# One-hots all on the vector engine, and the last halvings in SBUF: an edit of a graph-attention stage

## The chip, the core and the metric

The kernel runs on one core of a Trainium2 chip. The metric is device time in microseconds of one execution. Engines are named as in the profile: PE is TensorE, DVE VectorE, ACT ScalarE, POOL GpSimd, SP SyncE.

## The reference

A tower of three layers on (128, 128, 64): a convolutional tokenizer, an attention block and a graph layer. The graph layer is the one at hand. For 262,144 edges (src, dst) among 16,384 nodes, plus one loop per node, it does

```python
h = (x_flat @ W_gat).reshape(M, HEADS, NUM_EXPERTS)          # M = 16384, 4 x 4
e = leaky_relu(a_src[src] + a_dst[dst], 0.2)
ee = exp(e - segment_max(e, dst)[dst])
alpha = ee / (segment_sum(ee, dst)[dst] + 1e-16)
agg = segment_sum(h[src] * alpha[:, :, None], dst)
```

and then layer norm, a choice of two of four experts per node, and the experts' two-layer networks. What has to be fetched for each edge is the row of its source node: 16 values of `h` and 4 scores `a_src`, 20 floats.

## The kernel before, in words

The kernel runs in four stages: the tokenizer, beside which DVE sorts the edges by destination; attention; the graph stage (`graph`); and a last stage that gathers one row per node and mixes the experts (`mix_experts`).

**How edges lie.** Sorted edges lie 2048 to a partition. A column is 128 edges, one of each partition. `graph` takes them in 32 chunks of 64 columns (`CW`). The rows of the sources come in two ways. In chunks 0 to 2 all 64 columns, in chunks 3 to 31 the first 40 (`DMAC`), are gathered by POOL: `gather` (L1289) issues one indirect DMA per column (L1295) into `gathered`, one buffer for even and one for odd chunks, and SP copies a full buffer into its place in `ring` (`serve`, L1261 to L1271). Ahead of chunk 3's gathers POOL issues 128 scatters (L1305). The other 24 columns (`PEC`) of chunks 3 to 31 are looked up by matmul.

**The lookup by matmul.** All 16,384 rows of 16 values lie in SBUF in two planes (upper and lower part of each float), ordered so that row 512 m + r of the table stands at partition r mod 128, block r div 128 and columns 16 m to 16 m + 15. One slot, or batch, is two columns (`BT`); a chunk has 12 (`NB`), the stage 348. In a slot:
- a DMA on ACT's queue has already spread the sources' low bits over all partitions (`source_rows`, L1448);
- the one-hots compare them with each partition's row numbers, one per block k of four: DVE makes k = 0 and 1 (`make_hot`, L1655, instructions on L1664), ACT makes k = 2 and 3 as relu(1 - (x - r) squared) (`make_hot`, L1451, L1457 and L1460);
- PE (`gather_rows`, L1381) multiplies one-hots and table: 16 matmuls 128x128 by 128x512 into one of two PSUM buffers `rows_ps`. The result is for each edge 32 candidate rows of 16 values;
- DVE (`pick`, L1667) picks one of the 32 by the upper bits of the source: five halvings in PSUM, each a copy_predicated whose mask is one bit (`window_bits`, L1661), of 512, 256, 128, 64 and 32 elements (L1679), and a copy of the last 16 values of each column into `picked_rows` (L1681). That copy frees the PSUM buffer for PE.

After a chunk's last slot `place` (L1683) writes its 24 columns into `ring`: a multiply by the attention vector, a copy, and a reduce for the 4 scores (L1688, L1689, L1691).

**The scans.** DVE takes one chunk of the ring after another through a segmented softmax sum: `spread` (L1693), `score` (L1703, which waits for the ring's DMA and for `place`), `maximum`, `exponents`, `weigh` (L1735), and `sums` in four pieces. ACT computes the exponentials (L1482) and stores the results. `weigh` frees the chunk's place in the ring (`chunk_used`), for which `serve` of the chunk eight later (`RING`) waits. A table by slot (`scan_slots`, L1104) says in which slot each piece runs: scan 0 in chunk 7, then one scan per chunk, two in chunks 11, 15, 19, 23 and 27. After the last slot scans 30 and 31 remain. The experts' matmuls (PE L1369 and L1378), Gelus (ACT L1470) and bias sums (DVE L1653) are dealt out over the slots by `expert_step`.

**The order** is that of each engine's program. DVE in slot t makes the one-hots of t (waiting until PE is through with t - 2), picks t - 2, then does the slot's scan pieces and expert sum. PE in slot t waits for both engines' one-hots and for the pick of t - 2.

Of the kernel before, what the change touches and what calls it, by code (L numbers as in the profile page):

```python
# [10 lines left out]
ALU = mybir.AluOpType  # L11
# [23 lines left out]
KS = 4  # L35
# [1044 lines left out]
RING = 8  # L1080
# [43 lines left out]
def graph(nc, d, keys, cur, end_i, count, planes):  # L1124

    ctx = ExitStack()
    with ctx:
# [19 lines left out]
        picked = n.sb("picked_rows", [128, PEC, 16])  # L1147
        scored = n.sb("picked_scores", [128, PEC, 16])
# [7 lines left out]
        base = n.sb("rows_before", [128, 128])  # L1156
        part = n.sb("ranks_in_row", [128, 2, 128])
# [3 lines left out]
        endf = n.sb("end_float", [128, 128])  # L1161
        startf = n.sb("start_float", [128, 128])
        none = n.sb("no_edges", [128, 128])
        near = [n.sb(f"near_squared{i}", [128, 2, 128 * BT]) for i in range(2)]
# [156 lines left out]
        def _(pe):  # L1321
# [59 lines left out]
            def gather_rows(c, b):  # L1381
# [3 lines left out]
                pe.wait_ge(S("hot_near"), at + 1)  # L1385
                after(pe, S("picked"), at - 1)
# [14 lines left out]
            pe.wait_ge(S("picked"), batch(CHUNKS, 0))  # L1401
# [11 lines left out]
        def _(act):  # L1413
# [30 lines left out]
            def rows_of_sources(c):  # L1444

                after(act, S("hot_ready"), batch(c - 2, NB))
                after(act, S("hot_near"), batch(c - 2, NB))
                act.dma_start(src_row[c % 2][:, :], d["src_rows"][c * CW + DMAC:(c + 1) * CW, :].rearrange("f e -> (f e)").unsqueeze(0).broadcast_to([128, PEC * 128]))\  # L1448
                   .then_inc(S(f"src_in{c % 2}"), 16)

            def make_hot(c, b):  # L1451

                after(act, S("rows_ps"), batch(c, b) - 1)
                act.wait_ge(S(f"src_in{c % 2}"), 16 * ((c - ALL_DMA) // 2) + 16)
                after(act, S("hot_near"), batch(c, b) - 1)
                for k in range(2):
                    m = act.activation(near[b % 2][:, k, :], src_row[c % 2][:, 128 * BT * b:128 * BT * (b + 1)], ACT.Square, bias=lo_of[:, 1, 2 + k:3 + k])  # L1457
                m.then_inc(S("near"), 1)
                act.wait_ge(S("near"), batch(c, b) + 1)
                act.activation(pick_hot[b % 2][:, 2:4, :], near[b % 2][:, :, :], ACT.Relu, scale=-1.0, bias=one_col[:, :]).then_inc(S("hot_near"), 1)  # L1460
# [43 lines left out]

            rows_of_sources(ALL_DMA)
            rows_of_sources(ALL_DMA + 1)
            make_hot(ALL_DMA, 0)
            for c in range(ALL_DMA, CHUNKS):
                for b in range(NB):
                    at = batch(c, b)  # L1510
                    if b == NB - 1:
                        if c + 1 < CHUNKS:
                            make_hot(c + 1, 0)
                        if c + 2 < CHUNKS:
                            rows_of_sources(c + 2)
                    else:
                        make_hot(c, b + 1)
                    scan_steps(at)
                    q = expert_step(at)
                    if q is not None:  # L1520
                        experts(q // 8, q % 8)
                        if q % 8 == 0 and q:
                            store_y(q // 8 - 1)
# [597 lines left out]
```

## Time and profile before

| | us |
|---|---|
| median of 3 runs | 3906.92 |
| lowest, highest | 3900.62, 3912.79 |
| the profiled execution | 3902.04 |
| its span, first to last instruction | 3900.2 |
| PE busy | 3053.0 (78%) |
| DVE busy | 2801.8 (72%) |
| POOL busy | 2610.5 (67%) |
| ACT busy | 1878.2 (48%) |

The span holds one core's instructions. Busy shares are averages over four stages with different limits. The graph stage with its lookups by matmul lies between about 1980 and 3650 us; the last stage follows. On POOL a gather's busy time is the instruction alone, and the time from its end to the next start is called issue.

### The profile page before, as it was taken

The page shows a single profiled execution, that of the slowest core. Times are in us where ns is not written, and L with a number is a line of the kernel's source. Part 1 is how long each engine was busy: PE and PEld are TensorE (multiplying, and loading weights), DVE is VectorE, ACT ScalarE, POOL GpSimd, SP SyncE. Part 2 cuts the span into 40 slices and gives each one's busy share as a digit, 9 for nine tenths or more (in the row PEclk, how much of TensorE's full clock was granted, in tenths as well). Part 3 has the DMA queues.
Part 4 walks back from the last instruction along what each step waited for, and adds up shares of the span by engine and source line. Part 5 has one row for each costly group of instructions (what it writes and reads, how often), then busy time and mean ns, then how long its engine had stood idle before and what let it go on. Part 6 is the DMA issues. An engine that isn't in the chain of part 4 may idle for free. (4 is left out here: it accounts for less than half of the span.)

```text
span 3900.2 us, 45561 instructions
## 1 busy us (share of the span) xinstructions
PE 3053.0 (78%) x14002; PEld 2376.9 (61%) x14002; DVE 2801.8 (72%) x6306; ACT 1878.2 (48%) x5233; POOL 2610.5 (67%) x2312
## 2 busy tenths in 40 slices
PE   5899898989548888826889999999999999796000
PEld 4677676767437666624468777777777777575000
DVE  5798686767526565538966788888888878687267
ACT  3666766565425555506744444444544444342012
POOL 3577777777425454447767777777777777777584
PEclk9999999999768888858899999999999999898555
DMA  2000000011011111031111223333233323232632
GB/s 89 9 22 28 19 22 19 22 30 28 27 34 37 34 36 32 21 80 28 15 62 48 67 68 84 82 83 85 65 91 83 92 52 85 64 80 46 125 117 74
DMA packets 189696, 213.17 MB, mean 55 GB/s; under 512 B 127364, under 2 KB 158675, under 8 KB 181939
## 3 DMA queue, kind: packets, MB, share of 16 engines
q10 hardware_dynamic: 23328, 121.12, 8.7%
q1 hardware_dynamic: 114386, 73.40, 7.3%
q0 software_dynamic: 51776, 16.27, 5.2%
q8 instruction: 84, 1.38, 0.1%
q14 instruction: 122, 1.00, 0.1%
HBM read 120.45 MB, written 70.01 MB: 49 GB/s over the span
## 5 line engine op out<-in xcount | busy, mean ns | idle before, releaser
L1295 POOL DMA_INDIRECT gathered<-scratch_node_src,gather_index x1352 | 1325.8, 981 | 426.6 <-issue 411.9
L1390 PE MATMUL rows_ps<-table_plane,window_hot 128*128 128x512 f32 x5568 | 1347.7, 400 | 100.5 <-DVE picked_rows L1681 83.3
L1390 PEld LDWEIGHTS rows_ps<-table_plane,window_hot 128*128 128x128 f32 x5568 | 1051.1, 191 | 393.2 <-issue 147.5
L303 PE MATMUL conv_out<-conv_in,w_conv 128*128 128x512 f32 x3600 | 901.4, 414 | 177.8 <-DVE conv_in L174 128.2
L303 PEld LDWEIGHTS conv_out<-conv_in,w_conv 128*128 128x128 f32 x3600 | 703.7, 196 | 375.1 <-issue 151.4
L1679 DVE COPY_PREDICATED rows_ps<-window_bits,rows_ps 128x512 f32<-128x512 int32 (+4 forms) x1740 | 637.4, 366 | 49.8 <-PE rows_ps L1390 1.9
L1457 ACT ACTIVATE near_squared<-source_rows,window_rows 128x256 f32<-128x256 f32 x696 | 315.7, 502 | 632.7 <-PE rows_ps L1390 618.2
L206 DVE TENSOR_TENSOR keys<-keys 128x1024 f32<-128x1024 f32 x232 | 332.2, 1473 | 40.5 <-DMA keys<-keys 37.6
L1664 DVE TENSOR_SCALAR window_hot<-source_rows,window_rows 128x256 fp32r<-128x256 f32 x696 | 225.1, 364 | 106.6 <-PE rows_ps L1390 106.2
L1460 ACT ACTIVATE window_hot<-near_squared,one_column 128x512 fp32r<-128x512 f32 x348 | 251.7, 723 | 11.3
L375 ACT ACTIVATE relu<-relu,stat 128x128 f32<-128x128 f32 (+1 forms) x384 | 158.5, 504 | 169.7 <-POOL stat L446 169.7
L201 DVE TENSOR_TENSOR keys<-keys 128x512 f32<-128x512 f32 x220 | 189.5, 922 | 1.4
L1470 ACT ACTIVATE expert_hidden<-expert_hidden_ps,b_expert 128x512 f32<-128x512 f32 x128 | 81.1, 685 | 224.5 <-PE expert_hidden_ps L1369 224.5
L457 POOL TENSOR_TENSOR relu<-relu,ln_gain 128x1024 f32<-128x1024 f32 (+1 forms) x48 | 145.0, 3020 | 64.9 <-ACT relu L375 64.2
L366 ACT ACTIVATE act_dump<-relu,stat 128x128 bf16<-128x128 f32 (+1 forms) x384 | 155.4, 408 | 46.0 <-POOL stat L434 46.0
L2035 POOL DMA_INDIRECT segment_rows<-scratch_edge_state,end_index x128 | 140.4, 1097 | 38.7 <-issue 38.2
L1305 POOL DMA_INDIRECT scratch_dst_at_start<-node_dst_scores,start_index x128 | 126.9, 992 | 53.5 <-issue 42.6
L444 POOL TENSOR_TENSOR stat<-stat,minus_half 128x8 f32<-128x8 f32 x64 | 135.9, 2124 | 5.0
L1753 DVE TENSOR_TENSOR_SCAN state<-rescale_and_weight,state,weighted 128x64 f32<-128x64 f32 x512 | 139.1, 356 | 0.1
L440 POOL TENSOR_TENSOR stat<-stat,inverse_width 128x8 f32<-128x8 f32 x64 | 38.0, 594 | 146.2 <-ACT act_dump L366 145.9
L172 DVE CAST conv_in<-x_raw 128x1536 fp32r<-128x1536 f32 x16 | 15.4, 961 | 163.8 <-POOL x_raw L463 163.8
L1378 PEld LDWEIGHTS expert_out_ps<-w_expert,expert_hidden 128*128 128x128 f32 x1024 | 124.2, 192 | 5.3
(336 smaller groups left out, 4733.8 us busy)
## 6 DMA issues: line engine op xcount, KB each, us to landing
source_rows<-scratch_src_rows ACTq DMA_DIRECT2D x29, 1536.0 KB
scratch_edge_state<-state ACTq DMA_DIRECT2D x32, 768.0 KB
gathered<-scratch_node_src,gather_index POOLq DMA_INDIRECT x1352
scratch_expert_out<-expert_out ACTq DMA_DIRECT2D x16, 1024.0 KB, 4.0
x_raw<-in_x_dram ACTq DMA_DIRECT2D x16, 768.0 KB, 4.2
ring<-gathered SPq DMA_DIRECT2D x29, 400.0 KB, 3.1
scratch_res<-normed ACTq DMA_DIRECT2D x16, 512.0 KB, 2.6
res_group<-scratch_res SPq DMA_DIRECT2D x16, 512.0 KB
```

What stands on the lines that cost most here:

```text
L201: did(nc.vector.tensor_tensor(b[:, up, h], a[:, up, 0], a[:, up, 1], ALU.min if up == h else ALU.max))
L206: did(nc.vector.tensor_tensor(b[:, h], a[:, 0], a[:, 1], ALU.max if h else ALU.min))
L303: m = nc.tensor.matmul(out[:, bank, :].rearrange("p (b j) -> p b j", j=J), wt(a), src[par][:, b, :, dd, kh:kh + J], start=(i == 0 and q == ...
L366: o = act.activation(dump[k][:, b, :], src[:, b, :], ACT.Square, bias=stat[k][:, 1, b:b + 1], accum_out=stat[k][:, 2, b:b + 1])
L375: o = act.activation(src[:, b, :], src[:, b, :], ACT.Identity, scale=stat[k][:, 4, b:b + 1], bias=stat[k][:, 5, b:b + 1])
L457: nc.gpsimd.tensor_tensor(src[:, :, :], src[:, :, :], wide(k, gains[k]), ALU.mult).then_inc(S(f"gain{k}"), 1)
L1295: pool.indirect_dma_start(stage[par][:, f, :], None, d["node_src"], off(ap=idx[par][:, f:f + 1], axis=0))\
L1390: m = mm(gps[b % 2][:, t, :], pick_hot[b % 2][:, k, 128 * t:128 * t + 128], planes[plane][:, k, :, :].rearrange("p h c -> p (h c)"), start ...
L1457: m = act.activation(near[b % 2][:, k, :], src_row[c % 2][:, 128 * BT * b:128 * BT * (b + 1)], ACT.Square, bias=lo_of[:, 1, 2 + k:3 + k])
L1460: act.activation(pick_hot[b % 2][:, 2:4, :], near[b % 2][:, :, :], ACT.Relu, scale=-1.0, bias=one_col[:, :]).then_inc(S("hot_near"), 1)
L1664: m = v.tensor_scalar(pick_hot[b % 2][:, k, :], row_of, lo_of[:, 0, k:k + 1], None, ALU.is_equal)
L1679: v.copy_predicated(rows[:, :, 0:w], mask, rows[:, :, w:2 * w]).then_inc(S("halved"), 1)
```

## The change

Four things are changed, all in `graph`:
- DVE makes the one-hots for all four blocks (`for k in range(KS)`), and ACT's `make_hot` and its tiles go. PE waits for one semaphore fewer.
- DVE halves twice in PSUM, not five times; what is left is a quarter, 128 values per column. ACT copies it into SBUF (`evacuate`), into the tile `quarter_rows`, 24 columns of 128. PE waits for ACT's copy before it refills the buffer.
- `place` runs twice per chunk, on 12 columns each: three halvings in `quarter_rows` (of 768, 384 and 192 elements), then multiply, copy and reduce as before. It stands after the pick of each sixth slot, and waits for ACT's copies.
- To make room in SBUF the ring has 7 chunks, not 8, and five tiles used only ahead of the slots lie inside `quarter_rows`.

The diff, cut to its core:

```diff
-RING = 8
+RING = 7
...
-        picked = n.sb("picked_rows", [128, PEC, 16])
-        scored = n.sb("picked_scores", [128, PEC, 16])
+        quarter = n.sb("quarter_rows", [128, PEC, 128])
+        scored = n.sb("picked_scores", [128, PEC // 2, 16])
...
+        base = quarter[:, 0, :]
+        part = quarter[:, 1:3, :]
+        endf = quarter[:, 3, :]
+        startf = quarter[:, 4, :]
+        none = quarter[:, 5, :]
...
                 pe.wait_ge(S("hot_ready"), at + 1)
-                pe.wait_ge(S("hot_near"), at + 1)
-                after(pe, S("picked"), at - 1)
+                after(pe, S("quarter"), at - 1)
...
-            def make_hot(c, b):
-
-                after(act, S("rows_ps"), batch(c, b) - 1)
-                act.wait_ge(S(f"src_in{c % 2}"), 16 * ((c - ALL_DMA) // 2) + 16)
-                after(act, S("hot_near"), batch(c, b) - 1)
-                for k in range(2):
-                    m = act.activation(near[b % 2][:, k, :], src_row[c % 2][:, 128 * BT * b:128 * BT * (b + 1)], ACT.Square, bias=lo_of[:, 1, 2 + k:3 + k])
-                m.then_inc(S("near"), 1)
-                act.wait_ge(S("near"), batch(c, b) + 1)
-                act.activation(pick_hot[b % 2][:, 2:4, :], near[b % 2][:, :, :], ACT.Relu, scale=-1.0, bias=one_col[:, :]).then_inc(S("hot_near"), 1)
...
+            def evacuate(at):
+
+                c, b = ALL_DMA + at // NB, at % NB
+                act.wait_ge(S("halved"), 2 * at + 2)
+                after(act, S("placed"), 4 * (c - ALL_DMA - 1) + 2 * (b // (NB // 2)) + 2)
+                act.activation(quarter[:, BT * b:BT * (b + 1), :], gps[b % 2][:, :, 0:128], ACT.Copy).then_inc(S("quarter"), 1)
...
                     scan_steps(at)
+                    if at:
+                        evacuate(at - 1)
                     q = expert_step(at)
...
-                for k in range(2):
+                for k in range(KS):
                     m = v.tensor_scalar(pick_hot[b % 2][:, k, :], row_of, lo_of[:, 0, k:k + 1], None, ALU.is_equal)
...
-                for j in range(5):
+                for j in range(2):
                     w = 16 << (4 - j)
...
                     v.copy_predicated(rows[:, :, 0:w], mask, rows[:, :, w:2 * w]).then_inc(S("halved"), 1)
-                dve.wait_ge(S("halved"), 5 * at + 5)
-                v.tensor_copy(picked[:, BT * b:BT * (b + 1), :], rows[:, :, 0:16]).then_inc(S("picked"), 1)
...
+            def place(c, par, half):
...
+                dve.wait_ge(S("quarter"), batch(c, (half + 1) * NB // 2))
+                for j in range(3):
+                    w = 16 << (2 - j)
+                    if j:
+                        dve.wait_ge(S("narrowed"), 3 * done + j)
+                    mask = bits[par][:, 2 - j, n_ * half:n_ * (half + 1)].unsqueeze(2).broadcast_to([128, n_, w])
+                    v.copy_predicated(mine[:, :, 0:w], mask, mine[:, :, w:2 * w]).then_inc(S("narrowed"), 1)
```

Where the instructions stand now is seen at two places. The first is DVE in the stretch of a chunk in which a half is placed and a scan's exponents follow. Before, the slot with the chunk's place:

```order
L1664 TENSOR_SCALAR window_hot<-source_rows,window_rows 128x256 x2
L1679 COPY_PREDICATED rows_ps<-window_bits,rows_ps 128x2x256
L1679 COPY_PREDICATED rows_ps<-window_bits,rows_ps 128x2x128
L1679 COPY_PREDICATED rows_ps<-window_bits,rows_ps 128x2x64
L1679 COPY_PREDICATED rows_ps<-window_bits,rows_ps 128x2x32
L1679 COPY_PREDICATED rows_ps<-window_bits,rows_ps 128x2x16
L1681 COPY picked_rows<-rows_ps 128x32
L1688 TENSOR_TENSOR picked_scores<-picked_rows,source_attention 128x384
L1689 COPY ring<-picked_rows 128x24x16
L1691 TENSOR_REDUCE ring<-picked_scores 128x24x4
```

And now, the slot with the place of half a chunk:

```order
L1654 TENSOR_SCALAR window_hot<-source_rows,window_rows 128x256 x4
L1669 COPY_PREDICATED rows_ps<-window_bits,rows_ps 128x2x256
L1669 COPY_PREDICATED rows_ps<-window_bits,rows_ps 128x2x128
L1684 COPY_PREDICATED quarter_rows<-window_bits,quarter_rows 128x12x64
L1684 COPY_PREDICATED quarter_rows<-window_bits,quarter_rows 128x12x32
L1684 COPY_PREDICATED quarter_rows<-window_bits,quarter_rows 128x12x16
L1686 TENSOR_TENSOR picked_scores<-quarter_rows,source_attention 128x192
L1687 COPY ring<-quarter_rows 128x12x16
L1689 TENSOR_REDUCE ring<-picked_scores 128x12x4
```

Two halvings of a slot stay, four one-hots precede them, and the three others come once per six slots.

The second place is ACT around a scan's exponential. Before (L1457 and L1460 make one-hots, L1482 is the exponential, L1486 keeps the maximum, L1470 is a Gelu):

```order
L1457 ACTIVATE near_squared<-source_rows,window_rows 128x256 x2
L1460 ACTIVATE window_hot<-near_squared,one_column 128x512
L1482 ACT_TABLE_LOAD
L1482 ACTIVATE rescale_and_weight<-exponents 128x512
L1457 ACTIVATE near_squared<-source_rows,window_rows 128x256 x2
L1460 ACTIVATE window_hot<-near_squared,one_column 128x512
L1486 ACTIVATE state<-running_max 128x4x64
```

And now (L1496 is the copy out of PSUM, one per slot):

```order
L1496 ACTIVATE quarter_rows<-rows_ps 128x256 x5
L1468 ACT_TABLE_LOAD
L1468 ACTIVATE rescale_and_weight<-exponents 128x512
L1496 ACTIVATE quarter_rows<-rows_ps 128x256
L1472 ACTIVATE state<-running_max 128x4x64
L1496 ACTIVATE quarter_rows<-rows_ps 128x256 x3
L1456 ACT_TABLE_LOAD
L1456 ACTIVATE expert_hidden<-expert_hidden_ps,b_expert 128x512 x2
```

ACT's copies stand behind the exponential of their slot and ahead of its Gelus. POOL's and SP's instructions stand as they did.

## Rows read from the trace of the kernel before

**Rows 1.** Busy us (and count) of each engine from 2143 to 3300 us.
```profile
2143.00:3300.00 1157.00, 1105.63 (x5034) 869.89 (x5033) 995.87 (x3205) 549.25 (x945) 880.45 (x908) 0.98 0.30 79
```
**Rows 2.** Timeline: start, duration, engine, instruction; POOL's first gather, then around 2500 us.
```profile
2144.89 0.96 POOL L1295 DMA_INDIRECT gathered<-scratch_node_src,gather_index  x1 [0.30 <-issue]
...
2499.67 8.18 PE L1390 MATMUL rows_ps<-table_plane,window_hot 128*128 128x512 f32 x35
...
2500.56 0.62 DVE L1664 TENSOR_SCALAR window_hot<-source_rows,window_rows 128x256 fp32r<-128x256 f32 x2 [0.60 <-PE rows_ps L1390]
2500.97 1.03 POOL L1295 DMA_INDIRECT gathered<-scratch_node_src,gather_index  x1 [0.30 <-issue]
2501.09 1.97 DVE L1679 COPY_PREDICATED rows_ps<-window_bits,rows_ps 128x512 f32<-128x512 int32 x5
...
2502.30 0.95 POOL L1295 DMA_INDIRECT gathered<-scratch_node_src,gather_index  x1 [0.30 <-issue]
```
**Rows 3.** Waits from 3290 to 3420 us: total us, times, longest.
```profile
DVE score_sum L1710 <- DMA ring<-gathered: 21.8, 2, 11.2
```
**Rows 4.** Timeline at the end of the graph stage.
```profile
3622.20 0.95 POOL L1295 DMA_INDIRECT gathered<-scratch_node_src,gather_index  x1 [0.31 <-issue]
...
3627.22 0.68 DVE L1710 TENSOR_TENSOR score_sum<-ring,dst_scores 128x256 f32<-128x256 f32 x1 [28.67 <-DMA ring<-gathered]
...
3656.93 0.97 POOL L2035 DMA_INDIRECT segment_rows<-scratch_edge_state,end_index  x1 [0.47 <-POOL minus_half_each L2027]
```
**Rows 5.** Timeline of DVE in one slot of chunk 27.
```profile
3299.34 0.61 DVE L1664 TENSOR_SCALAR window_hot<-source_rows,window_rows 128x256 fp32r<-128x256 f32 x2
3299.86 1.97 DVE L1679 COPY_PREDICATED rows_ps<-window_bits,rows_ps 128x512 f32<-128x512 int32 x5
3301.87 0.19 DVE L1681 COPY picked_rows<-rows_ps 128x32 f32<-128x32 f32 x1
3301.98 2.57 DVE L1753 TENSOR_TENSOR_SCAN state<-rescale_and_weight,state,weighted 128x64 f32<-128x64 f32 x10
```
**Rows 6.** Groups of DVE by shape, 2206 to 3592 us: busy us, mean ns.
```profile
L1679 DVE COPY_PREDICATED rows_ps<-window_bits,rows_ps 128x512 f32<-128x512 int32 x296 | 202.7, 685 | 1.9 <-PE rows_ps L1390 1.9
...
L1679 DVE COPY_PREDICATED rows_ps<-window_bits,rows_ps 128x256 f32<-128x256 int32 x296 | 126.9, 429 | 10.2
...
L1740 DVE TENSOR_TENSOR weighted<-ring,rescale_and_weight 128x256 f32<-128x256 f32 x124 | 75.9, 675 | 46.9 <-ACT rescale_and_weight L1482 46.9
...
L1688 DVE TENSOR_TENSOR picked_scores<-picked_rows,source_attention 128x384 f32<-128x384 f32 x25 | 13.9, 558 | 0.8
L1691 DVE TENSOR_REDUCE ring<-picked_scores 128x96 f32<-128x384 f32 x25 | 13.6, 543 | 0.0
...
L1733 DVE TENSOR_TENSOR exponents<-exponents,reset 128x256 f32<-128x256 f32 x30 | 12.8, 426 | 3.1
...
L1689 DVE COPY ring<-picked_rows 128x384 f32<-128x384 f32 x25 | 9.0, 361 | 0.0
```
**Rows 7.** ACT's groups from 2300 to 3100 us, and its copies out of PSUM at 1721 us.
```profile
L1457 ACT ACTIVATE near_squared<-source_rows,window_rows 128x256 f32<-128x256 f32 x350 | 158.7, 502 | 309.5 <-PE rows_ps L1390 309.2
L1460 ACT ACTIVATE window_hot<-near_squared,one_column 128x512 fp32r<-128x512 f32 x175 | 126.6, 723 | 5.7
...
L1470 ACT ACTIVATE expert_hidden<-expert_hidden_ps,b_expert 128x512 f32<-128x512 f32 x64 | 40.6, 685 | 101.9 <-PE expert_hidden_ps L1369 101.9
...
L1482 ACT ACT_TABLE_LOAD x14 | 18.0, 1283 | 0.3
...
L1429 ACT ACTIVATE expert_hidden<-rows_ps x4: 597/597/599, 1721.6 to 1724.2; 128x512 f32<-128x512 f32 x4
```
**Rows 8.** Timeline: SP's copy of chunk 7 into the ring, DVE's weighing of scan 0.
```profile
2401.94 0.60 SPq L1271 DMA_DIRECT2D ring<-gathered  x1
...
2207.83 2.45 DVE L1740 TENSOR_TENSOR weighted<-ring,rescale_and_weight 128x256 f32<-128x256 f32 x4 [0.91 <-ACT rescale_and_weight L1482]
```
**Rows 9.** POOL's gathers in three stretches: ns min/median/max, first and last start.
```profile
L1295 POOL DMA_INDIRECT gathered<-scratch_node_src,gather_index x20: 943/947/993, 3598.4 to 3622.2; - x20
...
L1295 POOL DMA_INDIRECT gathered<-scratch_node_src,gather_index x46: 943/947/1153, 2148.7 to 2205.7; - x46
...
L1295 POOL DMA_INDIRECT gathered<-scratch_node_src,gather_index x1087: 941/947/1396, 2205.7 to 3590.9; - x182
```

More of the change, by code:

```diff
@@ L1160, in graph @@
         rows_le = [n.sb(f"rows_not_above{i}", [128, RANKED], F32R) for i in range(2)]
[L1161 to L1164, printed above, removed]
+        base = quarter[:, 0, :]
[3 more added lines that the diff above has]
+        none = quarter[:, 5, :]
         start_i = n.sb("start_index", [128, 128], U32)
@@ L1399, in _ @@
                         experts(q // 8, q % 8)
-            pe.wait_ge(S("picked"), batch(CHUNKS, 0))
+            pe.wait_ge(S("quarter"), batch(CHUNKS, 0))
             pe.wait_ge(S("join_in"), 2)
@@ L1523, in _ @@
                             store_y(q // 8 - 1)
+            evacuate(SLOTS - 1)
             for s in range(CHUNKS - 2, CHUNKS):
@@ L1681, in pick @@
-                v.tensor_copy(picked[:, BT * b:BT * (b + 1), :], rows[:, :, 0:16]).then_inc(S("picked"), 1)
-            def place(c, par):
+            def place(c, par, half):
+                n_ = PEC // 2
+                done = 2 * (c - ALL_DMA) + half
                 k = c % RING
-                own = ring[:, k * CW + DMAC:(k + 1) * CW, :]
-                dve.wait_ge(S("picked"), batch(c, NB))
-                v.tensor_tensor(scored[:, :, :], picked[:, :, :], att[:, :].unsqueeze(1).broadcast_to([128, PEC, 16]), ALU.mult).then_inc(S("scored"), 1)
-                v.tensor_copy(own[:, :, HEADS:], picked[:, :, :]).then_inc(S("placed"), 1)
-                dve.wait_ge(S("scored"), c - (ALL_DMA - 1))
+                own = ring[:, k * CW + DMAC + n_ * half:k * CW + DMAC + n_ * (half + 1), :]
+                mine = quarter[:, n_ * half:n_ * (half + 1), :]
+                dve.wait_ge(S("quarter"), batch(c, (half + 1) * NB // 2))
[5 more added lines that the diff above has]
+                    v.copy_predicated(mine[:, :, 0:w], mask, mine[:, :, w:2 * w]).then_inc(S("narrowed"), 1)
+                dve.wait_ge(S("narrowed"), 3 * done + 3)
+                v.tensor_tensor(scored[:, :, :], mine[:, :, 0:16], att[:, :].unsqueeze(1).broadcast_to([128, n_, 16]), ALU.mult).then_inc(S("scored"), 1)
+                v.tensor_copy(own[:, :, HEADS:], mine[:, :, 0:16]).then_inc(S("placed"), 1)
+                dve.wait_ge(S("scored"), done + 1)
@@ L1764, in picks @@
             def picks(slot):
-                if slot >= 0:
+                if 0 <= slot < SLOTS:
                     c, b = ALL_DMA + slot // NB, slot % NB
                     pick(c, b, c % 2)
-                    if b == NB - 1:
-                        place(c, c % 2)
+                if slot >= 1 and slot % (NB // 2) == 0:
+                    c, b = ALL_DMA + (slot - 1) // NB, (slot - 1) % NB
+                    place(c, c % 2, 2 * b // NB)
             dve.wait_ge(S("starts_cleared"), 64)
@@ L1784, in _ @@
                         experts(q // 8, q % 8)
-            for slot in range(SLOTS - 2, SLOTS):
+            for slot in range(SLOTS - 2, SLOTS + 1):
                 picks(slot)
-                q = expert_step(slot)
+                q = expert_step(slot) if slot < SLOTS else None
                 if q is not None:
```

17 lines of the change are left out of this document (4 added, 13 removed).

## The prediction

> **What bounds the kernel now.** I began with the engines' busy time in the main stretch [rows 1]. In the graph stage, from 2143 to 3300 us, PE is busy 1106 of 1157 us and DVE 996: that looks like a stage set by PE with DVE close behind, and a change that eases DVE looks promising. POOL shows only 880, but its rows must be read with the gap before each: every gather takes 0.95 us and is followed by 0.30 us of issue [rows 2], so POOL, too, is never free. It starts its first gather of this stage at 2144.89 us and its last, the 1160th (29 chunks of 40), at 3622.20 us: 1477.3 us over 1159 steps, 1.275 us each, without a hole.
>
> Then I asked who waits last. Already in chunks 27 and 28, DVE waits 21.8 us in two turns, the longer 11.2, for the DMA that puts gathered rows into the ring [rows 3]. The tail in order of time [rows 4]: last gather issued at 3622.20; first sum of the last scan at 3627.22, before which DVE waited 28.67 us for the ring copy; the next stage's first gather at 3656.93. At that end DVE has nothing left but this chunk. So this stage's end is **the start of the gather stream, plus 1160 times its pace, plus a fixed tail**. Everything that the change touches is work beside that stream. What may cost or give time is what moves the stream's start (nothing here does: the scatters ahead of it are untouched), its pace, or the 28.7 us of slack.
>
> **What the change does to DVE.** The price of a slot (one batch of two columns) is read from starts in one slot [rows 5]: the two one-hots start at 3299.34, the halvings at 3299.86, the copy at 3301.87, the next work at 3301.98: 2.64 us. After: two more one-hots of the same shape start 0.255 us apart, so the block takes 0.52 + 0.51 = 1.03 us; the halvings of 512 and 256 elements take 685 and 429 ns [rows 6] with 0.03 us between, and the next work can start some 0.08 us before the end: 1.07 us. Together 2.10 us, 0.54 less. Per chunk `place` now runs twice: halvings of 768, 384 and 192 elements in SBUF. No row shows one in SBUF; by the slope of the PSUM rows (256 ns for 256 more elements) they are 941, 557 and 365 ns, then multiply, copy and reduce over 192 elements, by the rows of 384 less 192 elements each about 0.36, 0.26 and 0.34 us. That is 2.82 us twice, 5.6 in place of 1.5 [rows 6], so 4.1 per chunk or 0.35 per slot. Net DVE: 0.19 us less per slot, some 65 us less over 348 slots. All of it is off the path: credited **0**. It makes DVE wait longer for the same gathers.
>
> **ACT.** Two squares of 502 ns and a relu of 723 ns per slot go, 1.73 us; a copy of 256 elements out of PSUM comes. Nearest rows: ACT's PSUM copy of 512 takes 597 ns and its square of 256 in SBUF 502 [rows 7], so I take 0.5 to 0.6 us, the longer one here. ACT gets lighter, but it enters PE's loop: PE may refill a PSUM buffer only after this copy. From the end of a batch's matmuls that is 1.03 + 1.15 + 0.6 = 2.8 us, while PE runs the other buffer's 16 matmuls, 35 of them in 8.18 us [rows 2] or 3.7 us. Queued ahead of a copy on ACT can stand an exponential with its table load of 1.28 us or two Gelus of 0.69 us that wait for PE's expert matmuls. They come in a third of the slots and PE has expert matmuls there too. Cost 0: what it may hold up over the stage is hidden by the 28.7 us of slack.
>
> **The ring of 7.** The store of chunk c must now wait for the weighing of scan c-7, not c-8. Chunk 7 was stored at 2401.94 us and scan 0 weighed at 2207.83 us [rows 8]: 194 us to spare, and that is the tightest, since scans catch up later. Cost 0 on SP and so on POOL's stage buffers. `base`, `endf` and the like lying inside the quarter tile are read before ACT's first copy: cost 0.
>
> **POOL's pace, the one term that counts.** With DVE idle, 20 gathers from 3598.4 to 3622.2 have a pace of 23.8 / 19 = 1.2526 us. From 2148.7 to 2205.7, before the scans' heavy part runs, 46 gathers have 57.0 / 45 = 1.267 [rows 9]. Over the stage it is 1.275. So DVE's work now stretches the stream by (1.2746 - 1.2526) x 1159 = 25.5 us. Where does it come from? Gathers beside PSUM halvings alone stay at 0.95; the one that starts 0.4 us into a one-hot pair takes 1.03 [rows 2]. In the early stretch the surplus is 45 x 0.0144 = 0.65 us; at PE's 3.7 us a slot it holds about 15 pairs of one-hots, 0.043 us a pair, with a `place` or so among it. One more pair per slot, in some 310 slots beside POOL's stream (348 less those before 2145 us), is at most 13 us; I take 9, as part of that surplus is the place's. The rest of the 25.5, some 14 us, stands beside the scans: per scan 3.7 us of tensor_tensor with two SBUF operands (4 of 675 and 3 of about 425 ns [rows 6]) and two or three small copies. The new SBUF halvings, 3.7 us per chunk with mask and data both in SBUF, are as long. Bounds: 0 if they behave like the PSUM halvings, and their whole length, 3.7 x 29 = 107 us, if a gather stood still for all of one. The nearest rows are the tensor_tensors: I take **8**. Nothing excludes a small gain, as POOL could fall into a luckier phase: -3. Sum: 9 + 8 = **+17 us**, bounds -3 to +25 with the tensor_tensor price.
>
> The Trainium skill (SBUF — State Buffer, "Who interferes with whom") says that DVE and GpSimd share one SBUF port pair as an exclusive lock, taken by a tensor_scalar in its 2-port mode and by an instruction with two SBUF inputs, and that the loser fully blocks. The one-hot that lengthens a gather agrees in kind; in size the trace does not: today's one-hots, 0.25 us each, cost a pair 0.043 us. By that rule moving halvings out of PSUM speaks against the change; its full price is the third rival.
>
> The profiled execution took 3902.0 us (span 3900.2), 4.9 under the median of 3906.9. The sum gives 3919 on that execution and 3924 on the median; I say **3922**. A measurement here can tell about 0.3%, 12 us, from no change: 3895 to 3919.
>
> **Rivals.**
> 1. *No interference worth measuring*: one-hots and SBUF halvings find POOL not at the port. For it: the median gather is 947 ns whether scans run or not [rows 9], so most are not touched. Against: the pace of 1.275 against 1.2526. Time: 3903 to 3912. Chance 0.33.
> 2. *The slots set the end after all (faster)*: if what DVE waited for at 3311 and 3362 us were not POOL's stream but slots held up earlier, 0.19 us x 348 would shorten the stage by up to 65 us: 3842. It decides once POOL shows holes before 3600 us. Against: POOL shows none. Chance 0.06, with the chance that POOL's pace gets better.
> 3. *The whole-length lock*: each SBUF halving stops POOL: 107 us more, 4010 and over. Against: 3.7 us of two-input tensor_tensors per scan cost some 0.5 us. Chance 0.03.
> 4. *ACT's copy late*: if Gelus and table loads hold the copy so that each slot after 3374 us loses over 0.6 us, the 50 slots to the end eat 28.7 us and more; at 0.8 us a slot, +12 us on top of the 17, 3935. For it: ACT serves Gelus and table loads in the order of its program, ahead of the copy. Against: 2.8 us stand against 3.7. Chance 0.05.
>
> **How the numbers follow.** Forecast 0.53, rivals 0.33, 0.06, 0.03, 0.05. The forecast's own range is 3912 to 3935. For 8 in 10 I take 3903 to 3942: rival 1 with the forecast and part of rival 4; left out are rivals 2 and 3 and the edges. Faster by over 0.3%: 0.06 (rival 2). Within 0.3%: 0.33 from rival 1 and 0.04 of the forecast's low end, 0.37. Slower: 0.49 + 0.03 + 0.05 = 0.57.
>
> **What the changed profile should show.** POOL without a hole from 2145 us on, pace about 1.289 us, last gather near 3639; DVE's wait for the last ring copy at 30 us or more, and its waits in chunks 27 and 28 longer than 11 us, or a new one in chunk 23; DVE's total lower by some 60 us; SBUF halvings near 0.94, 0.56 and 0.36 us; ACT's copies at 0.4 to 0.6 us. Wrong would be: a pace at or under 1.275 (rival 1); the last gather unmoved but a longer tail; a DVE wait for the last chunk that has vanished (rival 4); holes in POOL's row.

## The result and the profile after

The changed kernel took 3920.83 us (median of 18 runs, 3908.46 to 3930.91), the kernel before 3905.86 beside it (18 runs): ratio 1.0037, 95% interval 1.0026 to 1.0049, some 15 us slower. The forecast was 3922.

The profiled executions have spans of 3900.2 and 3920.2 us. I cut both at three starts of POOL: the graph stage's first gather, chunk 3's first gather, where the stretch of 1160 gathers (from here on **the stream**) begins, and its last gather.

| part | before, us | after, us | difference |
|---|---|---|---|
| start to the stage's first gather | 1703.66 | 1712.32 | +8.6 |
| to chunk 3's first gather | 441.2 | 439.5 | -1.7 |
| the stream | 1477.3 | 1490.6 | **+13.3** |
| last gather to the end | 278.0 | 277.7 | -0.3 |

The first part holds nothing that the change touches; it lay between 1692.0 and 1729.4 us in the executions profiled below, and 1729.4 is a repeat of the changed kernel. The stream is what answers to the change: pace 1490.6 / 1159 = 1.286 us against 1.275 [rows 9]. The gathers by line (count, min/median/max ns, first and last start), the kernel after:

```profile
L1294 POOL DMA_INDIRECT gathered<-scratch_node_src,gather_index x1160: 940/944/1942, 2151.9 to 3642.5; - x194
```

The median is 944 ns for 947 [rows 9]; the maximum has gone from 1396 ns to 1942. So the time came in a few long gathers: 39 of 1.3 us or more, where before had 13. Call what a gather takes beyond 0.944 us its surplus. The long gathers hold 23.4 us of surplus for 5.7 before, all others 20.0 for 24.1.

Two of them, in the timeline after (start us, length us, the idle time before in brackets):

```profile
2229.85 1.33 DVE L1751 TENSOR_TENSOR_SCAN state<-rescale_and_weight,state,weighted 128x64 f32<-128x64 f32 x5
2230.62 1.69 POOL L1294 DMA_INDIRECT gathered<-scratch_node_src,gather_index  x1 [0.30 <-issue]
2231.07 1.11 DVE L1654 TENSOR_SCALAR window_hot<-source_rows,window_rows 128x256 fp32r<-128x256 f32 x4
...
2276.89 0.94 POOL L1294 DMA_INDIRECT gathered<-scratch_node_src,gather_index  x1 [0.30 <-issue]
2277.93 2.10 DVE L1684 COPY_PREDICATED quarter_rows<-window_bits,quarter_rows 128x768 f32<-128x768 int32 x3
2278.06 0.38 ACT L1496 ACTIVATE quarter_rows<-rows_ps 128x256 f32<-128x256 f32 x1
2278.14 1.63 POOL L1294 DMA_INDIRECT gathered<-scratch_node_src,gather_index  x1 [0.30 <-issue]
2280.07 0.95 POOL L1294 DMA_INDIRECT gathered<-scratch_node_src,gather_index  x1 [0.30 <-issue]
```

The gather at 2230.62: the four one-hots start 0.45 us into it and end at 2232.18, and it ends just behind them, at 2232.31: 0.75 us late. The gather at 2278.14 starts 0.2 us into the three SBUF halvings and is 0.69 us late: it ends at 2279.77, behind the second halving (by its length near 2279.6) and ahead of the end of the third at 2280.03. The gather ahead of it, beside PSUM halvings, took 0.94.

The engines in the main stretch after (columns as in [rows 1]), and rows of the waits from 2145 to 3720 us (total us, times, longest):

```profile
2143.00:3300.00 1157.00, 1100.19 (x5022) 867.33 (x5021) 993.44 (x2867) 235.39 (x432) 883.05 (x900) 0.98 0.30 79
```

```profile
ACT quarter_rows L1496 <- DVE rows_ps L1669: 1061.2, 283, 20.0
POOL gathered L1294 <- issue: 353.5, 1160, 0.3
PEld rows_ps L1388 <- issue: 158.0, 115, 15.8
PE rows_ps L1388 <- ACT quarter_rows L1496: 95.9, 32, 15.0
DVE score_sum L1708 <- DMA ring<-gathered: 89.9, 9, 26.6
```

POOL waits for nothing but its own issue of 0.3 us, 1160 times: no hole. DVE is as busy as before [rows 1], and waits for the ring nine times. PE's 95.9 us of waits for ACT's copy, the longest 15.0, are no price of that copy: in the same window of before PE waited 83.3 us, in 32 turns too, for DVE's last copy of the pick:

```profile
PE rows_ps L1390 <- DVE picked_rows L1681: 83.3, 32, 11.4
```

The longest of after, in the timeline, PE's row and DVE's:

```profile
3133.54 0.68 DVE L1708 TENSOR_TENSOR score_sum<-ring,dst_scores 128x256 f32<-128x256 f32 x1 [16.98 <-DMA ring<-gathered]
...
3137.51 5.27 PE L1388 MATMUL rows_ps<-table_plane,window_hot 128*128 128x512 f32 x16 [14.96 <-ACT quarter_rows L1496]
```

DVE stands 16.98 us for gathered rows and goes on at 3133.54; the halvings come behind that, then ACT's copy, then PE, 4.0 us later. The whole loop stands still for a gather, and the releaser named is only its last link. Six of the 32 turns, 49.8 us, come so behind a wait for the ring. The other 26, 46.2 us, don't; the longer ones stand mostly where a scan's weighting holds DVE, as here:

```profile
2413.67 2.44 DVE L1738 TENSOR_TENSOR weighted<-ring,rescale_and_weight 128x256 f32<-128x256 f32 x4 [0.70 <-ACT rescale_and_weight L1468]
...
2416.03 1.34 DVE L1654 TENSOR_SCALAR window_hot<-source_rows,window_rows 128x256 fp32r<-128x256 f32 x4
...
2417.30 1.14 DVE L1669 COPY_PREDICATED rows_ps<-window_bits,rows_ps 128x512 f32<-128x512 int32 x2
...
2418.47 0.38 ACT L1496 ACTIVATE quarter_rows<-rows_ps 128x256 f32<-128x256 f32 x1 [4.11 <-DVE rows_ps L1669]
...
2419.00 6.28 PE L1388 MATMUL rows_ps<-table_plane,window_hot 128*128 128x512 f32 x17 [3.44 <-ACT quarter_rows L1496]
```

ACT had stood idle for 4.11 us and copies as soon as DVE's halvings end; 341 of the 348 copies start within 0.1 us of that end.

The tail answers to [rows 4], 20.4 us later:

```profile
3642.50 0.94 POOL L1294 DMA_INDIRECT gathered<-scratch_node_src,gather_index  x1 [0.30 <-issue]
...
3677.28 0.97 POOL L2034 DMA_INDIRECT segment_rows<-scratch_edge_state,end_index  x1 [0.47 <-POOL minus_half_each L2026]
```

```profile
3647.60 0.68 DVE L1708 TENSOR_TENSOR score_sum<-ring,dst_scores 128x256 f32<-128x256 f32 x1 [26.61 <-DMA ring<-gathered]
```

DVE's groups by shape, after, between 2206 and 3592 us (count, total us, mean ns, idle before):

```profile
L1654 DVE TENSOR_SCALAR window_hot<-source_rows,window_rows 128x256 fp32r<-128x256 f32 x1184 | 361.7, 367 | 77.9 <-PE rows_ps L1388 76.6
...
L1684 DVE COPY_PREDICATED quarter_rows<-window_bits,quarter_rows 128x768 f32<-128x768 int32 x49 | 50.6, 1033 | 0.0
...
L1684 DVE COPY_PREDICATED quarter_rows<-window_bits,quarter_rows 128x384 f32<-128x384 int32 x49 | 29.0, 592 | 1.7
...
L1684 DVE COPY_PREDICATED quarter_rows<-window_bits,quarter_rows 128x192 f32<-128x192 int32 x49 | 18.5, 378 | 1.7
```

### The profile page after: what moved, and what is told of

Same layout as the page of the kernel before. It is cut to its first block and busy times, and to the rows that moved or that the text cites. A ratio compares the mean times of both kernels' runs of the same rounds, so it can differ in the third digit from the quotient of the medians.

```text
span 3920.2 us, 44391 instructions
## 1 busy us (share of the span) xinstructions
PE 3062.6 (78%) x14002; PEld 2387.2 (61%) x14002; DVE 2810.7 (72%) x5871; ACT 1451.9 (37%) x4537; POOL 2625.5 (67%) x2312
## 5 line engine op out<-in xcount | busy, mean ns | idle before, releaser
L1294 POOL DMA_INDIRECT gathered<-scratch_node_src,gather_index x1352 | 1340.0, 991 | 426.2 <-issue 411.7
L1388 PE MATMUL rows_ps<-table_plane,window_hot 128*128 128x512 f32 x5568 | 1347.4, 400 | 113.9 <-ACT quarter_rows L1496 95.9
L1496 ACT ACTIVATE quarter_rows<-rows_ps 128x256 f32<-128x256 f32 x348 | 133.6, 384 | 1191.0 <-DVE rows_ps L1669 1189.9
L1654 DVE TENSOR_SCALAR window_hot<-source_rows,window_rows 128x256 fp32r<-128x256 f32 x1392 | 427.0, 368 | 138.9 <-PE rows_ps L1388 137.6
L1669 DVE COPY_PREDICATED rows_ps<-window_bits,rows_ps 128x512 f32<-128x512 int32 (+1 forms) x696 | 386.9, 556 | 15.9 <-PE rows_ps L1388 3.9
L1354 PE MATMUL rows_ps<-window_hot,rows_not_above 128*128 128x512 f32 x256 | 82.1, 447 | 55.0 <-DVE rows_not_above L1594 31.9
L1377 PE MATMUL expert_out_ps<-w_expert,expert_hidden 128*128 128x64 f32 x1024 | 121.2, 271 | 0.0
```

What stands on the lines that cost most here:

```text
L1294: pool.indirect_dma_start(stage[par][:, f, :], None, d["node_src"], off(ap=idx[par][:, f:f + 1], axis=0))\
L1377: o = mm(yps[:, j % 2, (b % 2) * EXPERTS * LAT + LAT * ex:(b % 2) * EXPERTS * LAT + LAT * ex + LAT], hid[:, 2 * ex + b % 2, 128 * j:128 * ...
L1388: m = mm(gps[b % 2][:, t, :], pick_hot[b % 2][:, k, 128 * t:128 * t + 128], planes[plane][:, k, :, :].rearrange("p h c -> p (h c)"), start ...
L1654: m = v.tensor_scalar(pick_hot[b % 2][:, k, :], row_of, lo_of[:, 0, k:k + 1], None, ALU.is_equal)
L1669: v.copy_predicated(rows[:, :, 0:w], mask, rows[:, :, w:2 * w]).then_inc(S("halved"), 1)
```

## The experiments

The stream's length repeats to 1 or 2 us, while whole spans differ by tens: a repeat of the changed kernel gave 1489.8 for 1490.6 (spans 3937.0 and 3920.2), one of the kernel of experiment 6 gave 1503.9 for 1505.6 (3949.0 and 3912.6). So each kernel is read by its stream and by its tail (last gather to the end of the span). "By the parts" is 1 + (stream - 1477.3 + tail - 278.0) / 3906. "Last wait" is the DVE wait for the ring at the last chunk, with the total of all such waits behind it.

| kernel | stream, us | tail, us | last wait (all), us | by the parts | ratio to before, 95% |
|---|---|---|---|---|---|
| before | 1477.3 | 278.0 | 28.7 (58.4) | | |
| after | 1490.6 | 277.7 | 26.6 (89.9) | 1.0033 | 1.0037 [1.0026, 1.0049] |
| 1 four one-hots on DVE alone | 1481.6 | 286.7 | none | 1.0033 | 1.0028 [1.0006, 1.0051] |
| 2 quarter alone | 1488.0 | 278.6 | 29.9 (103.0) | 1.0029 | 1.0049 [1.0028, 1.0069] |
| 3 SBUF halvings twice | 1499.9 | 324.2 | none | 1.0176 | 1.0201 [1.0178, 1.0223] |
| 4 one-hots in two pairs | 1493.5 | 277.9 | 28.7 (104.9) | 1.0041 | 1.0051 [1.0028, 1.0074] |
| 5 no SBUF halvings | 1476.4 | 277.6 | 33.0 (126.4) | 0.9997 | 1.0010 [0.9989, 1.0030] |
| 6 three halvings in PSUM | 1505.6 | 277.9 | 29.1 (107.0) | 1.0072 | 1.0085 [1.0057, 1.0113] |
| 7 all one-hots on ACT | 1464.3 | 277.9 | 10.3 (10.3) | 0.9966 | 0.9984 [0.9957, 1.0011] |
| 8 one-hots with accumulator | 1465.6 | 278.1 | 11.6 (11.6) | 0.9970 | 0.9982 [0.9959, 1.0004] |
| 9 three in PSUM, two one-hots | 1477.0 | 277.4 | 30.3 (88.4) | 0.9998 | 1.0012 [0.9991, 1.0034] |
| 10 copies with accumulator too | 1465.1 | 278.4 | 4.9 (4.9) | 0.9970 | 0.9970 [0.9953, 0.9987] |

Every interval but that of experiment 3, which misses it by 0.0002, holds the figure worked out from stream and tail; most ratios lie a little above it. The tail is 277.4 to 278.6 us wherever a last wait is left. By whole times alone, experiments 5, 7, 8 and 9 can't be told from before. The diffs below show the core lines of each edit.

**1 and 2: each half of the change alone.** Experiment 1 is the kernel before with DVE's loop over all four one-hots and ACT's squares and relu taken out:

```diff
-                pe.wait_ge(S("hot_near"), at + 1)
...
-                        make_hot(c, b + 1)
...
-                for k in range(2):
+                for k in range(KS):
                     m = v.tensor_scalar(pick_hot[b % 2][:, k, :], row_of, lo_of[:, 0, k:k + 1], None, ALU.is_equal)
```

> The kernel before, with the one-hots' part of the change alone: DVE makes all four, ACT none; the five PSUM halvings, the ring of 8 and the place stay. Theory P (the end is POOL's stream of 1160 gathers, and DVE stretches it by what it does in SBUF; of the 13.3 us by which the stream grew, 11.5 stand at the SBUF halvings): the stream stays within 1477 to 1483 us, unless the slots now end later than POOL. Rival H (the one-hots are the cause, since four in a row hold the port): the stream is 1485 us or more. Rival S (the slots set the end): DVE has 0.5 us more per slot and nothing less, so if the slots set the end or get to, DVE's wait for the last ring copy (28.7 us before) vanishes and the time grows by more than the stream does, by 30 us or more.

Experiment 2 is the changed kernel with one-hots 2 and 3 back on ACT (with one buffer for the squares):

```diff
+                for k in range(2):
+                    m = act.activation(near[:, k, :], src_row[c % 2][:, 128 * BT * b:128 * BT * (b + 1)], ACT.Square, bias=lo_of[:, 1, 2 + k:3 + k])
...
-                for k in range(KS):
+                for k in range(2):
```

> The changed kernel with the one-hots undone: ACT makes two of four as before (with one buffer for the squares, so each square waits for the relu before it), and also copies the quarter out of PSUM; DVE halves twelve columns in SBUF. Theory P: the SBUF halvings alone stretch POOL's stream by 9 to 13 us, to 1486 to 1490 us, and the time is 0.2 to 0.35% over before. Rival H: the stream is back at 1477 to 1480 us and the time is that of before. Rival S (ACT's copy in PE's loop is the cause): ACT is now the busiest it has been, with 2.1 us per slot, so the time is well over that of the changed kernel.

Experiment 1: stream 1481.6, **+4.3** for the one-hots; 38 gathers of 1.3 us or more. Experiment 2: stream 1488.0, **+10.7** for the quarter with its SBUF halvings. Both halves cost; together they would make 15.0, the change measured 13.3. Both lie where the theory P had them, though experiment 2's whole time (1.0049) is above its 0.2 to 0.35%. Experiment 1 shows more: without the halved PSUM work, DVE carries two more one-hots in each slot, its last wait of 28.7 us is gone and the tail is 8.7 us longer. Its gathers by line:

```profile
L1295 POOL DMA_INDIRECT gathered<-scratch_node_src,gather_index x1160: 940/944/1529, 2161.6 to 3643.2; - x194
```

**3: each SBUF halving issued twice.**

```diff
-                for j in range(3):
+                for i in range(6):
+                    j = i // 2
```

> The changed kernel with every SBUF halving issued twice in a row; the second writes the same values again. Theory P: the 11.5 us at SBUF halvings double, and POOL's stream goes from 1490.6 to 1500 to 1504 us; the time grows by 10 to 14 us over the changed kernel (3931 to 3935), with DVE's wait for the last ring copy still over 10 us. Rival H: the stream stays at 1490 us. Rival S: 0.33 us more DVE per slot, with PE at 95%, moves the time by more than the stream grows.

The stream is 9.3 us longer than after, in size close to what the first set costs; the surplus of all gathers that overlap an SBUF halving went from 11.7 to 24.3 us. The forecast of the time, 10 to 14 us more, missed; it rose by some 70: DVE has some 92 us more of halvings between 2206 and 3592 us (97.2, 56.5 and 35.9 us in place of 50.6, 29.0 and 18.5), and that is beyond its slack. DVE's row before the last chunk's first sum now has no wait for the ring, and POOL stands 66 us idle behind its last gather:

```profile
3666.62 0.94 POOL L1294 DMA_INDIRECT gathered<-scratch_node_src,gather_index  x1 [0.30 <-issue]
3733.88 0.94 POOL L1314 DMA_INDIRECT end_row<-scratch_edge_state,first_end  x1 [66.31 <-issue]
```

After had 20.0 us there. So here the slots set the end, 46 us late.

**4: the four one-hots in two pairs**, one pair ahead of the PSUM halving of 512 elements and one behind it, with as many one-hots as after:

```diff
+                    if j == 0 and hots:
+                        two_hots(*hots, 2)
```

> The changed kernel with the four one-hots in two pairs: two, the halving of 512 in PSUM, two, the halving of 256. In the changed kernel's trace gathers of 1.6 to 1.9 us stand where a gather meets all four in a row; none was over 1.4 us before, with pairs. Theory P with its part on runs (the port is held over a run of one-hots issued back to back): gathers of 1.6 us and over beside one-hots vanish, the stream shrinks by 4 to 9 us to 1482 to 1487 us, the rest staying with the SBUF halvings. Rival N (it is the number of one-hots, not their order): the stream stays at 1490 us.

A miss: stream 1493.5, 2.9 us longer than after, where 1482 to 1487 was expected. Breaking up the run takes away the long stalls (20 gathers of 1.3 us or more against 39, none over 1.6) and puts many small ones in their place: the gathers under 1.3 us hold 36.6 us of surplus for 20.0. Nothing is won.

**5: the SBUF halvings left out.** What is placed in the ring is one of the eight candidate rows left, as a rule not the wanted one; all else runs.

```diff
-                    v.copy_predicated(mine[:, :, 0:w], mask, mine[:, :, w:2 * w]).then_inc(S("narrowed"), 1)
```

> The changed kernel with the three SBUF halvings of each half chunk left out, so that the rows it places are the wrong ones of eight; everything else stays. Theory P: the part of the stream that stands at them (11.5 us by count in the changed kernel's trace, 10.7 by the kernel with them alone) goes, and the stream is 1478 to 1482 us, near that of the kernel with the one-hots alone (1481.6); the time is 0 to 0.15% over before. Rival H: 1488 us or more.

Stream 1476.4: **14.2 us** less than after, back at the length of before, and the long gathers with it (12). With experiment 2 (+10.7) this gives the halvings' price from two sides.

**6: one more halving in PSUM.** ACT then copies 64 elements a column, and only 384 and 192 elements are halved in SBUF, 0.97 us in place of 2.0 each time:

```diff
-                for j in range(2):
+                for j in range(3):
                     w = 16 << (4 - j)
...
-                for j in range(3):
-                    w = 16 << (2 - j)
+                for j in range(2):
+                    w = 16 << (1 - j)
```

> The changed kernel with one halving more in PSUM (three, of 512, 256 and 128), so that ACT copies 64 values a column and DVE halves twice in SBUF (384 and 192 elements): the longest of the SBUF halvings goes. Theory P, by length: of 2.0 us of SBUF halvings per half chunk 1.03 go, so about half of 10.7 us: the stream is 1484 to 1487 us. If the count of SBUF halvings matters and not their length, a third goes: 1487. DVE has 0.15 us more per slot, within the headroom. Time 0.2 to 0.3% over before.

A miss, and a large one: stream 1505.6, 15 us longer than after with half of the suspected work gone. It is no accident of one execution (1503.9 in the repeat). 61 gathers took 1.3 us or more, and 59 of them overlap one-hots. The surplus of gathers beside SBUF halvings fell from 11.7 to 2.3 us, that of gathers beside one-hots rose from 20.7 to 44.2. One of them:

```profile
2259.28 1.69 POOL L1295 DMA_INDIRECT gathered<-scratch_node_src,gather_index  x1 [0.30 <-issue]
2259.73 1.12 DVE L1655 TENSOR_SCALAR window_hot<-source_rows,window_rows 128x256 fp32r<-128x256 f32 x4
```

Gathers of 1.69 us start at 2259.28, 2310.73 and 2362.49, a chunk apart, and each time the four one-hots start 0.45 us later. So the place at which the block falls into a gather can repeat chunk after chunk. What it costs goes by that place, and not simply: in this trace 14 blocks that began 0.3 to 0.4 us into a gather lengthened it by 0.04 us at most, 23 that began at 0.2 to 0.3 by 0.21 us on average and 37 at 0.4 to 0.5 by 0.29. The theory that the cost goes by the length of the SBUF operations alone fell here.

**9: the same step with two one-hots**, experiment 2 with three halvings in PSUM (diff as for 6).

> The kernel with the quarter's part alone (ACT makes two one-hots as before), now with three halvings in PSUM and two in SBUF. With four one-hots in a row on DVE the same step took the stream from 1490.6 up to 1505.6 us, where 1484 to 1487 had been expected. Theory F (SBUF halvings cost by their length, and the surplus of that run stood at the four one-hots, whose hits on POOL hang on where in a gather they fall): from 1488.0 the stream goes down, to 1481 to 1485 us. Rival G (the eighth is itself bad for POOL): it goes up, to over 1490 us.

Stream 1477.0 against 1488.0: now the smaller halvings do save, 11.0 us, more than the 3 to 7 expected, and only 9 gathers are long. Gathers beside SBUF halvings hold 2.8 us of surplus for 18.5 in experiment 2. Between experiments 9 and 6 stand two one-hots per slot and 28.6 us; between before and experiment 1 the same two cost 4.3.

**7: all four one-hots on ACT.**

```diff
+                for h in range(2):
+                    after(act, S("hot_near"), 2 * at + h - 1)
+                    for k in range(2):
+                        m = act.activation(near[h][:, k, :], src_row[c % 2][:, 128 * BT * b:128 * BT * (b + 1)], ACT.Square, bias=lo_of[:, 1, 2 * h + k:2 * h + k + 1])
...
-                for k in range(2):
-                    m = v.tensor_scalar(pick_hot[b % 2][:, k, :], row_of, lo_of[:, 0, k:k + 1], None, ALU.is_equal)
```

> The kernel before with the one-hots moved the other way: ACT makes all four, DVE none. Theory P: what one-hots on DVE cost POOL today goes. Gathers that overlap a one-hot hold 15 us of surplus in the trace of before, of which some stands at other work in the same gather: the stream shrinks by 4 to 12 us, to 1465 to 1473 us, and the time by 0.1 to 0.3%, if ACT with 3.4 us of one-hots per slot (and Gelus, exponentials and table loads beside it) still keeps up with slots of 4.6 us. Rival A: ACT becomes what sets the slots; then DVE's wait for the last ring copy vanishes and the time is that of before or more. Rival N (one-hots don't touch POOL): stream 1477 us.

Stream 1464.3, 13.0 us shorter than before: this is what the pair on DVE cost. The whole time, 0.9984 of before, is within the noise.

**8: the kernel before, its two one-hots written with an accumulator output** that nobody reads:

```diff
-                    m = v.tensor_scalar(pick_hot[b % 2][:, k, :], row_of, lo_of[:, 0, k:k + 1], None, ALU.is_equal)
+                    m = v.tensor_scalar(pick_hot[b % 2][:, k, :], row_of, lo_of[:, 0, k:k + 1], None, ALU.is_equal, ALU.add, accum_out=hits[:, b % 2, k:k + 1])
```

> The kernel before; DVE's two one-hots per slot are issued in the form that also adds up its result (accum_out, into a spare tile that nothing reads), every value of the one-hots as before. By the slope of the shapes (256 elements in 347 ns, 512 in 480) the present form moves two elements per cycle; if the form with the sum moves one, each takes 0.42 us or more and a readout of 0.08, and DVE has some 0.3 us more per slot, within its headroom. Theory M (it is the fast form of the one-hot that holds what POOL needs, as the move of all one-hots to ACT took 13 us off the stream): the stream shrinks although the one-hots get longer, to 1464 to 1470 us, and the time by 0 to 0.3%. Rival L (any one-hot on DVE costs POOL by its length): the stream stays at 1477 us or grows. [...]

Stream 1465.6, nearly that of experiment 7, though DVE still makes the same one-hots and each takes longer (470 ns and a readout of 82, where the plain form takes 363 in the same stretch of before):

```profile
L1665 DVE TENSOR_SCALAR_CACHE_REDUCE window_hot<-source_rows,window_rows 128x256 fp32r<-128x256 f32 x596 | 258.3, 470 | 25.3 <-PE rows_ps L1391 24.7 <-issue 0.3
L1665 DVE DVE_READ_ACCUMULATOR window_hot<-source_rows,window_rows 128x1 f32 x596 | 48.6, 82 | 0.0
```

So it isn't that DVE is busy, nor for how long, but the form of the instruction. A shift of phase, as in experiment 6, is the rival; against it, the gain stands at the one-hots themselves: of the gathers that overlap a one-hot, but no tensor_tensor and no copy, 354 hold 9.2 us of surplus before, and here 336 hold 2.7. The Trainium skill (SBUF — State Buffer, "Who interferes with whom") names `copy`, `cast` and `tensor_scalar` as operations that can take the port pair shared with GpSimd, "not the form that also writes out its accumulator". The one-hots of this run agree, 1465.6 us for 1477.3. What is left above the idle pace is 1465.6 - 1159 x 1.2526 = 13.8 us. A gather that suffers still, in this kernel, stands beside the weighting, which has two SBUF operands:

```profile
2502.48 2.46 DVE L1741 TENSOR_TENSOR weighted<-ring,rescale_and_weight 128x256 f32<-128x256 f32 x4 [2.63 <-ACT rescale_and_weight L1483]
2502.52 1.39 POOL L1296 DMA_INDIRECT gathered<-scratch_node_src,gather_index  x1 [0.30 <-issue]
```

**10: two of DVE's copies in the accumulator form as well**, the placing copy and the small one of the running maximum, on top of 8:

```diff
-                v.tensor_copy(own[:, :, HEADS:], picked[:, :, :]).then_inc(S("placed"), 1)
+                v.tensor_scalar(own[:, :, HEADS:], picked[:, :, :], 0.0, None, ALU.add, ALU.add, accum_out=hits[:, 0, 2:3]).then_inc(S("placed"), 1)
```

> The kernel before with the two one-hots of DVE in the form with the sum, and now also its two fp32 copies within SBUF that run beside POOL's stream, the one of place (L1689) and the one of four elements in score (L1714), as an addition of 0 in that form. Those gathers that overlap the two copies hold 3 us of surplus in the run before this one (7.7 in the trace of before). Theory M: the stream goes from 1465.6 to 1461 to 1464 us, against 1452 us at DVE's idle pace (1.2526 us a gather), the rest standing at instructions with two SBUF inputs; the time is 0.2 to 0.4% under that of before, unless the slots, whose last slack was 11.6 us, now set the end. Rival L: the stream stays at 1465.6 us, as copies cost by their length.

A miss for the part on copies: stream 1465.1, where 1461 to 1464 was expected; the copies give nothing that the stream shows. The placing copy takes 545 ns and a readout of 82 in this form, for 361. The time, 3896.28 against 3907.56 us of before, ratio 0.997 [0.9953, 0.9987], is the one of this study whose interval lies below 1, and faster than both kernels of the case. The stream says that experiments 7, 8 and 10 are alike, and their intervals overlap; their gain is the one-hots'.

## Why the prediction was right, and where it was off

**What bounds the end: right.** The end is the start of the gathers, the stream and a fixed tail. Ten kernels of quite different loads on DVE and ACT have tails within 1.2 us of each other, while their streams differ by 41 us. The two exceptions, experiments 1 and 3, are the kernels in which the last wait for the ring is gone.

**POOL's pace, +17: right in sign and place, measured +13.3.** Pace 1.286 for 1.289. That the last gather came at 3642.5 for 3639 is partly chance, as the stream began 7.0 us later than in the execution before. Of its two terms:
- One more pair of one-hots, 9: experiment 1 gives 4.3, and 2.6 lies between experiment 2 and after. That is the worse sized term. The price of the first pair was about right: 11.7 to 13.0 us by experiments 7 and 8, where 0.043 us a pair over some 310 slots makes 13. What failed is that a second pair was taken to cost as much as the first. Experiments 6 and 9 show that it is not a constant at all: there two more one-hots cost 28.6 us.
- SBUF halvings, 8: 10.7 by experiment 2, 14.2 by experiment 5. The rows of the tensor_tensors were near enough to take, but the price is a third to three quarters above theirs.

The two misses had opposite signs, so the sum was better than its terms, and that is luck. The whole time came within 1.2 us of the forecast, closer than the terms deserve; of the measured 15 us the stream explains 13.3, and the interval reaches from 10 to 19.

**The rest of the surplus, 14 us beside the scans:** with no one-hot in the way the stream keeps 12.5 (experiment 7) to 13.8 us (8) above the idle pace, as worked out. In the trace of experiment 7 the 272 gathers that overlap a tensor_tensor hold 13.6 us of all 17.0 us of surplus, 6.2 of it in the 80 beside the weighting. So the place is shown; that the tensor_tensors are the cause no run isolates.

**DVE, 65 us less: wrong, off the path.** DVE's total of the page went from 2801.8 to 2810.7 us. By the page the one-hots rose by 202 us (427.0 for 225.1 in 348 slots) where 0.51 us a slot makes 177; PSUM halvings and copies fell by 316 where 1.05 us a slot makes 365, since the starts of [rows 5] hold gaps between dependent halvings that a busy time doesn't. And the SBUF halvings took 1033, 592 and 378 ns for 941, 557 and 365. It cost the forecast nothing, since nothing had been credited for it.

**DVE's waits: half right.** They grew, 58.4 to 89.9 us in nine, one of 17.0 us in chunk 24 among them, where before had 0.5 and the forecast named chunk 23; those in chunks 27 and 28 are 13.7 and 13.0 us, for 10.5 and 11.2. But the last became 26.6 us, not 30 or more: what is won is waited for chunk by chunk, since DVE can't run ahead of the gathers by more than its order allows. The last wait is so no measure of the whole slack, though its absence shows that the slack is used up.

**ACT's copy: right in effect**, at 384 ns a little under the 0.4 to 0.6. PE waited 95.9 us for it, but half of that behind a wait for the ring and most of the rest behind DVE's weighting, and before it had waited 83.3 us for DVE in the same place; the tail unmoved (277.7 us) shows that the end didn't feel it. The ring of 7 and the buffers inside the quarter tile: nothing in after's waits points to them.

**The rivals.** No interference (1): fell, by after, 5, 7 and 8. Slots set the end and it gets faster (2): fell; experiment 7 eases DVE by all one-hots and gains only what the stream does. The whole-length lock (3): in single gathers it is so, 1.69 us against 0.94; as a sum it fell, 14 us or less for 107 us of halvings, as most fall where no gather is touched. The Trainium skill (SBUF — State Buffer, "Who interferes with whom") says that the loser "fully blocks", and it limits the case of two SBUF inputs to a GpSimd instruction that reads SBUF, a condition that the prediction left out. The rows of 1.69 and 1.63 us agree with the blocking. ACT's copy late (4): fell, as the copies start right behind DVE's halvings.

**Still open:** what within a gather is sensitive. In the rows shown, one-hots that start 0.45 us into it delay it until they end, and the bins of experiment 6 show that others beside it cost next to nothing; no run shows what the gather does at that moment. I could not foretell 28.6 us in one kernel and 4.3 in another from it.

## What to carry to other kernels

Before an engine with high busy time is eased, look whether another one runs a long row of like operations with no gap but its issue: its count times its pace is the bound, and all else is judged by what it does to that pace. Beside a stream of indirect DMAs of POOL, fp32 work of VectorE from SBUF to SBUF can cost although both engines seem independent. Here it helped to make one-hots on ScalarE or in the accumulator form; copies in that form gave nothing, and leaving a halving more in PSUM won 11 us in one kernel and lost 15 in another. So change it, then measure the stream and the number of gathers over 1.3 us. Where whole times scatter by 20 us, compare the stretch itself, which here repeated to 2 us.

## What the runs showed of the hardware that was not expected

- A plain one-hot of 128x256 took 363 ns on average, the one with an accumulator output 470 and 82 for the readout; the slower form shortened the stream by 11.7 us.
- Two more one-hots in each slot cost the stream 2.6 or 4.3 us in two kernels and 28.6 in another, where the block's place in the gather repeated from chunk to chunk (2259.28, 2310.73 and 2362.49 us).
- Predicated copies with mask and data in SBUF took 1033, 592 and 378 ns for 768, 384 and 192 elements, and 685 and 429 for 512 and 256 in PSUM [rows 6]; the former delay a gather beside them (1.63 us for 0.94), the latter don't: in the trace of before 222 gathers overlap PSUM halvings and their copy alone, with 0.5 us of surplus in all.
- The small copy of the running maximum, 128x4, took 336 ns on average in the kernel before, and 153 ns with 82 for the readout in the accumulator form of experiment 10.
